# Attention outputs gathered by DMA into a model-dimension layout, half normalized in the tail, with a reordered lead

## The chip, the cores and the metric

The kernel runs on one core of a Trainium2 chip. The metric is the device time of one execution in microseconds (us), the median of several runs. Engines: TensorE (PE, its weight loads PEld), VectorE (DVE), ScalarE (ACT), GpSimd (POOL), SyncE (SP). SP, ACT and POOL each issue DMAs from their own queue; all DMAs move through the same 16 DMA engines.

## The reference

One cross-attention block and one mixture of experts, in float32:

```python
# x: 1024 queries x 128, ctx: 6404 keys x 128, H = 16 heads of width 8
q, k, v = proj(layernorm(x), Wq, bq), proj(ctx, Wk, bk), proj(ctx, Wv, bv)
logits = where(mask, -1e8, q @ k.T)          # mask True = key not allowed
attn = softmax(logits) @ v / sqrt(8)
x = x + attn @ Wo.T + bo
h = layernorm(x)
w = top-2 of softmax(h @ wr.T + rb), renormalized, over 7 experts
x = x + expert(h, shared) + sum_e w[e] * expert(h, e)   # silu(h@g.T)*(h@u.T) @ d, inner width 352
```

A query whose row of the mask allows no key gets the mean of the values.

## The kernel before

Keys are padded to 6656 columns in 26 blocks of 256. The mask is counted first (TensorE products with ones over six 1 MB pieces and a half one), and from it the kernel finds how many blocks hold an allowed key. Here five of them are worked on (`nblk` is 5): four at the tail, whose keys and values are made early, and one more in a short loop (L808 to L820 on PE).

Keys and queries are split into three bfloat16 parts. The part rows of the keys are written to a DRAM scratch `k_scr`, replicated, and loaded back by head into `k_buf`: rows 0 to 47 of each half are key parts, rows 48 to 50 (`MAX_ROW` to `MASK_ROW`) hold constant -1 for subtracting the running maximum, row 51 is the mask row. The tail part of the first two head pairs is loaded by four DMAs on ACT's queue (L642, semaphores `first_in`), the mask row by two on SP's (L312), and right after them SP loads the other 2.7 MB of the context (L317, `ctx_in`). That load is needed only for the sum over all context columns, from which the mean of the values is made: one ScalarE activation over 128x6656 elements with an accumulated output (L672, `csum`).

Attention has 16 stages (`NU`): stage u is head pair u // 2 and half u % 2 of the queries (c, 512 queries). A stage has five units, one per key block. In a unit TensorE makes scores with keys on partitions (L840), ScalarE takes their exponential (L681), TensorE multiplies them with the values (L884, in the bank `OB`). A ones column beside the values makes the ninth output row, the denominator. Four groups (2 heads x 2 key halves b) stand at partitions 0, 32, 64 and 96 of the bank, each 8 numerator rows and 1 denominator row. The row maxima are found one stage ahead: TensorE makes scores with queries on partitions (L864), VectorE reduces them (L1194), then once a stage reduces over blocks (L1199) and transposes (L1204), POOL splits the result in three (L534 to L540), SP stores it to DRAM (L356) and loads it back in another layout into `q_st` (L361, `max_in`), for which PE waits at the start of the stage. TensorE's program runs eight units (`full + LAG`) of maxima ahead before the first exponential. Twelve query selections (`select_late`, L754) are placed between these units; ScalarE evacuates them (L667, `q_late`), and a selection from the fifth on waits for an earlier evacuation. Only when all twelve are evacuated does PE begin stage 0. ScalarE has the `csum` activation (L672) between the last of them and the first exponential.

At a stage's end ScalarE copies the output bank to slot u of `o_sb` (L686, `o_evac`).

The tail: 64 TensorE products with the selection matrix `sel` (L1012) put 128 queries of two heads on partitions and sum the two key halves; VectorE normalizes (L1215 to L1227: flag of an empty row, denominator, reciprocal over 64 elements, product, mean of the values where empty), in two calls, one for each half c. PE transposes the result (L732), ACT and DVE evacuate it, PE multiplies it with `Wo` (L1032), DVE adds the residual (L1242) and does the second layernorm over 1024 elements a partition (L1106 to L1114; ACT takes the root, L616), PE transposes again (L732), the copies are evacuated (L706, L1247), and DVE splits them in a high and a low part (L1251 to L1254, `V_SPLIT`) while PE makes the router's logits (L1041). Then DVE splits the first expert's weights (L1263 to L1267), and PE begins the experts (L1057, L1068), four rounds of two experts.

SP's queue runs in program order: the rest of head pair 0 (`load_rest(0)`), a wait for it, head pair 1, six mask rows, then for each stage u the store and load of the maxima and, for even u, tail and rest of head pair u // 2 + 2; then both first experts' weights, then the others as the experts go on. Engines count their steps on `dve_step`, `act_step` and `pe_step`; most DVE steps of the tail wait for the one before.

## Time and profile before

| what | us |
|---|---|
| median of 3 runs | 458.64 (457.74 to 458.81) |
| profiled execution | 457.88 |
| its span, first to last instruction | 456.0 |
| PE busy, DVE busy, ACT busy, POOL busy | 382.0, 313.9, 236.7, 37.5 |
| mean granted clock | 0.913 |

The profiled execution is 1.88 us longer than its span. Busy times are sums over the whole span; a matmul's end is modelled, so they tell which engine works in a stretch and not how far it is from its peak. The chain of work that ended last is PE for 61% of the span, ACT 11%, issue 10%, DVE 9%, DMA 6%. A granted clock of 1.0 is TensorE's level of 2.4 GHz, 0.5 that of 1.2 GHz.

### The profile page before, as it was taken

To read this page: it belongs to the slowest core of one execution; us is meant where nothing else is said; L and a number is where in the kernel's file an instruction comes from. 1 tells how busy PE (TensorE), PEld (TensorE's weight loads), DVE (VectorE), ACT (ScalarE), POOL (GpSimd) and SP (SyncE) were. 2 spreads that over 40 slices of the span, in tenths; PEclk is the share of its full clock that TensorE was granted. 3 is DMA by queue.
4 is the path that set the end of the run, shared out by engine and by line. 5 is a ranking of instruction groups with operands and counts; after the bars stand their busy time and mean duration, and the time that the engine had idled before them with its cause. 6 is when DMAs were issued, how large, how long until landed. Compare 5 with 4: busy or idle time off the path is not lost.

```text
span 456.0 us, 8745 instructions
## 1 busy us (share of the span) xinstructions
PE 382.0 (84%) x2954; PEld 206.6 (45%) x2973; DVE 313.9 (69%) x428; ACT 236.7 (52%) x422; POOL 37.5 (8%) x104
## 2 busy tenths in 40 slices
PE   2695474899999999999999987994379999999996
PEld 1672121222222222222222211793368888888885
DVE  7743396699999999999999940006676465655743
ACT  1212137788898888888988888201014232233221
POOL 8702000000000000000000000000000000000000
PEclk9998596799999999999999999955558999999999
DMA  7994400000000000000000002000000110211101
GB/s 250 356 323 150 177 13 27 4 2 26 6 27 3 17 15 4 26 3 28 5 3 4 5 11 88 1 0 0 0 1 2 49 47 0 53 42 47 47 0 46
DMA packets 23279, 21.74 MB, mean 48 GB/s; under 512 B 5864, under 2 KB 20248, under 8 KB 23112
## 3 DMA queue, kind: packets, MB, share of 16 engines
q1 hardware_dynamic: 20912, 18.33, 13.2%
q10 hardware_dynamic: 2184, 2.26, 1.5%
q8 instruction: 23, 0.38, 0.4%
q0 software_dynamic: 144, 0.64, 0.3%
q14 instruction: 16, 0.13, 0.1%
HBM read 17.60 MB, written 3.52 MB: 46 GB/s over the span
## 4 chain that ended last, share of the span: by engine, by line
PE 61%; ACT 11%; issue 10%; DVE 9%; DMA 6%; ACTq 1%; DVEq 1%; SPq 0%
PE PS L1057 15%; PE PS L884 13%; ACT ctx_all L681 10%; PE PS L1068 9%; PE PS L840 9%; DMA k_buf<-in_mask 6%; PE PS L864 6%; PE PS L1012 4%; DVE tmp_b L1194 3%; PE PS L754 2%; PE PS L746 1%; PE PS L732 1%; PE PS L1032 1%; ACTq L694 1%; ACTq L680 1%
## 5 line engine op out<-in xcount | busy, mean ns | idle before, releaser
L1194 DVE TENSOR_REDUCE tmp_b<-PS 128x1024 f32 x160 | 187.4, 1219 | 25.5 <-PE PS L864 22.3
L681 ACT ACTIVATE ctx_all<-PS 128x512 f32<-128x512 f32 x320 | 166.7, 603 | 32.6 <-PE PS L840 32.6
L840 PE MATMUL PS<-q_st,k_buf 52*128 52x512 bf16 x320 | 93.5, 387 | 20.3 <-ACT ctx_all L681 19.3
L884 PE MATMUL PS<-ctx_all,v_all 128*9 128x512 f32 x640 | 84.3, 599 | 4.4 <-ACT ctx_all L681 3.8
L864 PE MATMUL PS<-k_buf,q_st 52*128 52x256 bf16 x640 | 65.7, 276 | 12.4 <-issue 8.0
L1057 PE MATMUL PS<-xn_parts,w_parts 128*128 128x512 f32 (+1 forms) x288 | 72.4, 408 | 1.1 <-DVE w_parts L1267 1.1
L840 PEld LDWEIGHTS PS<-q_st,k_buf 52*128 52x128 bf16 x320 | 23.8, 93 | 108.8 <-ACT ctx_all L681 85.2
L717 ACT ACTIVATE v_all<-PS 128x512 f32<-128x512 f32 (+1 forms) x48 | 28.6, 596 | 70.9 <-PE PS L1057 70.8
L1057 PEld LDWEIGHTS PS<-xn_parts,w_parts 128*128 128x128 f32 (+1 forms) x288 | 52.7, 186 | 15.7 <-issue 1.5
L1317 DVE TENSOR_TENSOR v_all<-v_all,PS 128x512 f32<-128x512 f32 (+1 forms) x48 | 32.6, 685 | 27.3 <-ACT v_all L717 27.2
L864 PEld LDWEIGHTS PS<-k_buf,q_st 52*128 52x128 bf16 x640 | 27.2, 95 | 48.8 <-DVE tmp_b L1194 28.0
L1068 PEld LDWEIGHTS PS<-w_dn,v_all 128*128 128x128 f32 (+1 forms) x384 | 44.7, 191 | 1.3
L1068 PE MATMUL PS<-w_dn,v_all 128*128 128x128 f32 (+1 forms) x384 | 44.8, 274 | 0.0
L1325 DVE SCALAR_TENSOR_TENSOR x_sb<-PS,w_cur,x_sb 128x128 f32<-128x128 f32 x64 | 18.0, 344 | 17.6 <-PE PS L1068 17.6
L1012 PE MATMUL PS<-sel,o_sb 128*128 128x18 f32 x128 | 22.2, 332 | 0.0
L1012 PEld LDWEIGHTS PS<-sel,o_sb 128*128 128x128 f32 x128 | 22.2, 276 | 0.0
L534 POOL CAST max_p<-maxT 128x32 bf16<-128x32 f32 x16 | 3.4, 209 | 204.0 <-DVE maxT L1204 204.0
L667 ACT ACTIVATE q_st<-PS,q_bias 128x512 bf16<-128x512 f32 x12 | 8.2, 687 | 20.7 <-PE PS L754 20.7
L884 PEld LDWEIGHTS PS<-ctx_all,v_all 128*9 128x9 f32 x640 | 9.5, 88 | 19.7 <-issue 14.9
L746 PE MATMUL PS<-ones,k_buf 128*128 128x1 fp8e4 x416 | 11.9, 165 | 4.7 <-DMA k_buf<-in_mask 4.7
L703 ACT ACTIVATE o_sb<-PS 128x512 f32<-128x512 f32 x1 | 0.6, 597 | 28.7 <-PE PS L732 28.7
L746 PEld LDWEIGHTS PS<-ones,k_buf 128*128 128x128 fp8e4 x416 | 11.6, 101 | 7.9 <-DMA k_buf<-in_mask 4.0
(153 smaller groups left out, 215.6 us busy)
## 6 DMA issues: line engine op xcount, KB each, us to landing
k_buf<-in_mask SPq DMA_DIRECT2D x6, 1024.0 KB, 10.2
w_gu<-in_gu SPq DMA_DIRECT2D x8, 352.0 KB, 2.9
ctx_all<-in_ctxT SPq DMA_DIRECT2D x1, 2688.0 KB, 11.8
k_buf<-k_scr SPq DMA_DIRECT2D x12, 102.0 KB
w_dn<-in_dn SPq DMA_DIRECT2D x8, 128.0 KB, 2.8
k_scr<-o_sb ACTq DMA_DIRECT2D x1, 768.0 KB, 7.8
k_scr<-w_gu POOLq DMA_DIRECT2D x1, 624.0 KB, 8.3
x_sb<-in_x SPq DMA_DIRECT2D x1, 512.0 KB, 4.6
```

The source lines that it names most:

```text
L681: nc.scalar.activation(prob[:, group, k, :], PS[:, banks[k], :], ACT.Exp).then_inc(exp_done, 1)
L717: nc.scalar.activation(sg[0:n, k % 3, :], PS[0:n, k % 3, :], ACT.Silu) \
L746: last = nc.tensor.matmul(PS[:, 0, t0 + t:t0 + t + 1], mask_f8[:, n % 3, j, t * KT:(t + 1) * KT], ones_8[:, :], start=j == 0, stop=j == QT ...
L840: last = nc.tensor.matmul(PS[:, banks[k], :], keys, q_st[rows_of(h), s, c * 512:(c + 1) * 512], start=True, stop=not masked)
L864: last = nc.tensor.matmul(PS[:, bank + h, t * BLK:(t + 1) * BLK], q_st[rows_of(h), s, q0:q0 + P], keys, start=True, stop=not masked)
L884: last = nc.tensor.matmul(PS[32 * g:32 * g + HW + 1, OB, :], values, prob[:, RING[u][n][1], 2 * b + h, :], start=False, stop=True, skip_gr ...
L1012: last = nc.tensor.matmul(PS[:, MB + (4 * c + j) // 2, o0:o0 + 18], o_sb[:, 2 * p + c, j * P:(j + 1) * P], sel[:, :, :].rearrange("p h w - ...
L1057: last = nc.tensor.matmul(PS[0:n, 3 * a + k % 3, :], w_parts[:, b, jw, a * I + o:a * I + o + n], xn_parts[:, jx, c * 512:(c + 1) * 512], s ...
L1068: last = nc.tensor.matmul(PS[:, 6 + c, t * P:(t + 1) * P], hid[0:n, c, ic, t * P:(t + 1) * P], w_dn[0:n, b, ic, :], start=ic == 0, stop=ic ...
L1194: nc.vector.tensor_reduce(max_all[:, bass.ds(it, 1), :] .rearrange("p n (h t) -> p (n h) t", h=2)[:, :, 2 * g:2 * g + 2], PS[:, bank:bank ...
L1317: nc.vector.tensor_tensor(hid[0:n, c, ic, :], sg[0:n, k % 3, :], PS[0:n, 3 + k % 3, :], ALU.mult).then_inc(hid_done, 1)
L1325: ins = nc.vector.scalar_tensor_tensor(tile, PS[:, 6 + c, t * P:(t + 1) * P], w_cur[:, b, 4 * c + t:4 * c + t + 1], tile, ALU.mult, ALU.add)
```

## The change

**Tail.** `o_sb` becomes a ring of 8 slots (`RINGS`). For each stage eight DMAs from SBUF to SBUF (`gather_heads`) copy the four groups of 8 numerator rows into `gath[:, b, c, :]` at partitions s*16 + h*8, that is, with the model dimension on partitions, and each denominator row, broadcast to 8 partitions, into `gath[:, 2 + b, c, :]`. SP issues them for stage u - 2 after the maxima and key loads of stage u, for stage 14 between the two first weight loads, for stage 15 half on SP and half on ACT. The gathered stages hold numerator and denominator as 128 x 512 for each query half. `normalize(c)` works in that layout; POOL adds the numerators of the two key halves and the mean for empty rows. The transposition before `Wo` falls away, since the product takes `attT` directly; `Wo`, residual and the layernorm sums are done by halves, c = 0 before `normalize(1)`. The mean of the values is one product with a 128x1 right side at the start of the last stage. The weight split of the first expert moves ahead of `normalize(0)`. ACT loads the root's table ahead.

`gather(u)` waits for `o_evac` of stage u and calls `gather_heads`. `layernorm_sums` is the layernorm's six steps up to the root, now on 512 elements a call; `layernorm_scale` is the reciprocal of the root and the product, on 1024.

**Lead.** The three constant rows and the 48 key rows of the first loads are separate DMAs; the constant ones go ahead of the wait for the stored keys. The context load goes to ACT's queue behind the key rows. The `csum` activation and a first exponential (for its table) go before the twelve late evacuations, and the wait of SP for `load_rest(0)` with `load_rest(1)` goes behind the maxima of stage 0. POOL makes no `sel`.

```diff
+RINGS = 8
-        o_sb = sb("o_sb", [P, NU, 512])
+        stage_out = sb("stage_out", [P, 2 * RINGS, 512])
+        o_sb = stage_out[:, 0:RINGS, :]
+        gath = stage_out[:, RINGS:2 * RINGS, :].rearrange("p (n c) q -> p n c q", c=QC)
+        attT = tmp_a[:, :, :].rearrange("p t d -> p (t d)")
+        den1 = tmp_b[:, :, :].rearrange("p t d -> p (t d)")
...
+        def gather_heads(queue, u, heads):
+            s, c = divmod(u, QC)
+            for h in heads:
+                rows = slice(s * 2 * HW + h * HW, s * 2 * HW + (h + 1) * HW)
+                for b in range(2):
+                    r0 = 32 * (2 * h + b)
+                    queue.dma_start(gath[rows, 2 + b, c, :],
+                                    o_sb[r0 + HW:r0 + HW + 1, u % RINGS, :].unsqueeze(1)
+                                    .to_broadcast([1, HW, 512])).then_inc(o_taken[u % RINGS], 16)
+                    queue.dma_start(gath[rows, b, c, :], o_sb[r0:r0 + HW, u % RINGS, :]) \
+                        .then_inc(o_taken[u % RINGS], 16)
@@ sync
             load_mask_row(0)
-            sp.dma_start(ctx_all[:, 0:TAIL0 - BLK], ctxT[:, 0:TAIL0 - BLK]).then_inc(ctx_in, 16)
...
             load_rest(0)
-            passed(k_rest_in, nblk * 32)
-            load_rest(1)
             for u in range(1, 4):
                 load_mask_row(u)
             for u in range(NU):
...
+                if u == 0:
+                    passed(k_rest_in, nblk * 32)
+                    load_rest(1)
                 if c == 0 and s + 2 < NS:
...
                     load_rest(s + 2)
+                if u >= 2:
+                    gather(u - 2)
             load_expert(0, 0)
+            gather(NU - 2)
             load_expert(1, 1)
+            gather(NU - 1, (0,))
@@ gpsimd
+            for c in range(QC):
+                for n in range(c, RINGS, QC):
+                    pool.wait_ge(o_taken[n], 2 * 16 * 8)
+                nc.gpsimd.tensor_tensor(gath[:, 0, c, :], gath[:, 0, c, :], gath[:, 1, c, :], ALU.add) \
+                    .then_inc(num_sum, 1)
+                pool.wait_ge(num_sum, c + 1)
+                pool.wait_ge(dve_step, V_NONE[c])
+                nc.gpsimd.tensor_tensor(gath[:, 0, c, :], gath[:, 0, c, :], gath[:, 3, c, :], ALU.add) \
+                    .then_inc(num_ready, 1)
@@ scalar
+            act.wait_ge(neg_stored, 16)
+            act.wait_ge(consts, N_CONST)
+            for s in range(2):
+                for h in range(2):
+                    act.dma_start(k_buf[h * HALF + MAX_ROW:h * HALF + MASK_ROW, s, TAIL0:TP],
+                                  k_scr[2 * s + h, MAX_ROW:MASK_ROW, TAIL0:TP]).then_inc(first_in[s], 16)
...
-                    act.dma_start(k_buf[h * HALF:h * HALF + MASK_ROW, s, TAIL0:TP],
-                                  k_scr[2 * s + h, :, TAIL0:TP]).then_inc(first_in[s], 16)
+                    act.dma_start(k_buf[h * HALF:h * HALF + MAX_ROW, s, TAIL0:TP],
+                                  k_scr[2 * s + h, 0:MAX_ROW, TAIL0:TP]).then_inc(first_in[s], 16)
+            act.dma_start(ctx_all[:, 0:TAIL0 - BLK], ctxT[:, 0:TAIL0 - BLK]).then_inc(ctx_in, 16)
...
+            act.wait_ge(ctx_in, 17)
+            act.wait_ge(ctx_copied, nblk)
+            act.wait_ge(k_mm, nblk)
+            nc.scalar.activation(ctx_all[:, :], ctx_all[:, :], ACT.Copy, accum_out=csum[:, :]).then_inc(csum_done, 1)
+            act.wait_ge(csum_done, 1)
+            nc.scalar.activation(st8[:, 5, 0:1], zeros_b[:, 0:1], ACT.Exp).then_inc(exp_warm, 1)
             for n in range(QC * (NP - 2)):
...
-            act.wait_ge(ctx_in, 17)
-            act.wait_ge(ctx_copied, nblk)
-            act.wait_ge(k_mm, nblk)
-            nc.scalar.activation(ctx_all[:, :], ctx_all[:, :], ACT.Copy, accum_out=csum[:, :]).then_inc(csum_done, 1)
-            act.wait_ge(csum_done, 1)
...
                 act.wait_ge(pv_done, nblk * (u + 1) + EB)
+                if u >= RINGS:
+                    act.wait_ge(o_taken[u % RINGS], 16 * 8)
...
+            act.wait_ge(o_evac, NU)
+            gather_heads(act, NU - 1, (1,))
+            nc.scalar.activation(st8[:, 5, 0:1], zeros_b[:, 0:1], ACT.Sqrt).then_inc(root_warm, 1)
@@ tensor
+            for c in range(QC):
+                pe.wait_ge(dve_step, V_ATT[c])
+                for t in range(4):
+                    q0 = c * 512 + t * P
+                    last = nc.tensor.matmul(PS[:, 2 + c, t * P:(t + 1) * P], attT[:, q0:q0 + P], wo_sb[:, :],
+                                            start=True, stop=True)
                 step(last)
-            pe.wait_ge(o_evac, NU - 2)
-            gather_outputs(0, range(NP - 1))
-            gather_outputs(1, range(NP - 1))
-            pe.wait_ge(o_evac, NU)
-            gather_outputs(0, range(NP - 1, NP))
-            gather_outputs(1, range(NP - 1, NP))
-            pe.wait_ge(dve_step, V_ATT)
-            for c in range(QC):
-                transpose_tiles(tmp_a, c, c)
...
@@ vector
+            for n in range(2):
+                dve.wait_ge(o_taken[n], 2 * 16 * 8)
             split_weights(0, 48, None)
+            dve.wait_ge(mean_mm, 1)
+            step(nc.vector.tensor_scalar(v_mean[:, :], PS[:, MB, 0:1], 1.0 / T, None, ALU.mult))
+            def normalize(c):
+                for n in range(c, RINGS, QC):
+                    dve.wait_ge(o_taken[n], 2 * 16 * 8)
+                total = den1[:, c * 512:(c + 1) * 512]
+                step(nc.vector.tensor_tensor(gath[:, 2, c, :], gath[:, 2, c, :], gath[:, 3, c, :], ALU.add))
+                step(nc.vector.scalar_tensor_tensor(gath[:, 3, c, :], gath[:, 2, c, :], 0.0,
+                                                    v_mean[:, :].to_broadcast([P, 512]), ALU.is_equal, ALU.mult))
+                step(nc.vector.scalar_tensor_tensor(total, gath[:, 2, c, :], 0.0, gath[:, 2, c, :],
+                                                    ALU.is_equal, ALU.add))
+                step(nc.vector.reciprocal(total, total))
+                dve.wait_ge(num_ready, c + 1)
+                step(nc.vector.tensor_tensor(attT[:, c * 512:(c + 1) * 512], gath[:, 0, c, :], total, ALU.mult))
+            def add_attention(c):
+                rows = slice(4 * c, 4 * c + 4)
+                flat = acc[:, rows, :].rearrange("p t d -> p (t d)")
+                dve.wait_ge(pe_step, 8 + c)
+                step(nc.vector.scalar_tensor_tensor(flat, PS[:, 2 + c, :], float(HW) ** -0.5, flat, ALU.mult, ALU.add))
+                layernorm_sums(acc, rows)
+            normalize(0)
+            dve.wait_ge(acc_ready, 1)
+            add_attention(0)
+            normalize(1)
+            add_attention(1)
+            layernorm_scale(4)
```

## Rows read from the trace of the kernel before

**Rows 1.** windows: length, busy PE, PEld, DVE, ACT, POOL, clock, DMA share, GB/s

```profile
44.30:51.40 7.10, 0.00 (x0) 0.00 (x0) 0.00 (x0) 0.01 (x1) 1.73 (x3) 0.56 0.87 335
51.40:80.30 28.90, 18.75 (x109) 5.30 (x111) 21.66 (x20) 15.29 (x16) 0.91 (x4) 0.80 0.09 25
80.30:288.50 208.20, 188.72 (x1526) 52.77 (x1542) 177.69 (x173) 174.17 (x335) 13.64 (x60) 0.99 0.06 15
288.50:339.50 51.00, 33.67 (x178) 32.42 (x178) 21.08 (x43) 4.57 (x6) 0.00 (x0) 0.56 0.00 0
339.50:456.00 116.50, 112.57 (x672) 96.51 (x672) 66.90 (x157) 33.95 (x53) 0.00 (x0) 0.97 0.11 33
```

**Rows 2.** timeline of the lead, 33 to 84 us; start, length, engine, line

```profile
33.85 1.55 ACTq L642 DMA_DIRECT2D k_buf<-k_scr  x4
...
34.48 2.34 POOL L454 TENSOR_TENSOR x_sb<-x_sb,bo_sb 128x1024 f32<-128x1024 f32 x1 [13.96 <-DVE bo_sb L1148]
...
41.09 0.51 SPq L317 DMA_DIRECT2D ctx_all<-in_ctxT  x1
...
51.46 0.61 PE L864 MATMUL PS<-k_buf,q_st 52*128 52x256 bf16 x4 [8.02 <-issue]
...
73.13 5.74 ACT L672 ACTIVATE ctx_all<-ctx_all 128x6656 f32<-128x6656 f32 x1
...
73.33 0.39 PE L840 MATMUL PS<-q_st,k_buf 52*128 52x512 bf16 x2 [0.49 <-issue]
...
78.97 1.28 ACT L681 ACT_TABLE_LOAD   x1
...
83.56 2.35 DVE L1194 TENSOR_REDUCE tmp_b<-PS 128x1024 f32 x2 [7.08 <-PE PS L864]
```

**Rows 3.** the chain that ended last, two places in the attention loop

```profile
101.33 1.23 DVE tmp_b L1194
...
127.14 1.23 DVE tmp_b L1194
```

**Rows 4.** timeline of the end of attention and the tail, 269 to 340 us

```profile
269.21 0.52 SPq L356 DMA_DIRECT2D m_scr<-max_p  x1
...
271.41 0.58 SPq L361 DMA_DIRECT2D q_st<-m_scr  x2
...
276.90 0.60 ACT L686 ACTIVATE o_sb<-PS 128x512 f32<-128x512 f32 x1
...
286.28 2.20 PE L884 MATMUL PS<-ctx_all,v_all 128*9 128x512 f32 x16
...
288.73 22.19 PE L1012 MATMUL PS<-sel,o_sb 128*128 128x18 f32 x128
...
330.72 1.23 DVE L1114 TENSOR_TENSOR tmp_b<-tmp_b,st 128x1024 f32<-128x1024 f32 x1
...
334.92 3.55 PE L1041 MATMUL PS<-wr_sb,o_sb 128*128 128x7 f32 x16 [0.94 <-DVE o_sb L1247]
...
339.54 5.91 PE L1057 MATMUL PS<-xn_parts,w_parts 128*128 128x512 f32 x13 [1.07 <-DVE w_parts L1267]
```

**Rows 5.** DMA issues of the page: KB each, median us to landing

```profile
w_gu<-in_gu SPq DMA_DIRECT2D x8, 352.0 KB, 2.9
ctx_all<-in_ctxT SPq DMA_DIRECT2D x1, 2688.0 KB, 11.8
```

**Rows 6.** issue of the mask rows: ns min/median/max on SyncE's queue

```profile
L312 SPq DMA_DIRECT2D k_buf<-mrow_bf x8: 798/806/998, 39.2 to 63.3; - x8
```

**Rows 7.** groups by line and form, 286 to 345 us: busy, mean ns

```profile
L1032 PE MATMUL PS<-wo_sb,o_sb 128*128 128x128 f32 x16 | 3.8, 429 | 0.9 <-DVE o_sb L1237 0.9
...
L1227 DVE TENSOR_TENSOR tmp_a<-tmp_a,tmp_b 128x512 f32<-128x512 f32 x2 | 1.4, 692 | 0.1
...
L1217 DVE RECIPROCAL v_all<-v_all 128x64 f32<-128x64 f32 x2 | 1.1, 554 | 0.1
...
L1113 DVE RECIPROCAL st<-st 128x8 f32<-128x8 f32 x1 | 0.2, 203 | 0.3 <-ACT st L616 0.3
```

173 lines of the change are left out of this document (65 added, 108 removed).

## The prediction

> **What bounds the kernel now.** I read the busy time by stretch first, to see which stage has which limit [rows 1]. The attention loop takes 208.2 us with DVE busy for 177.7, PE for 188.7 and ACT for 174.2; the tail between attention and experts takes 51.0 us at a mean clock of 0.56 with DVE busy for 21.1 of them; the experts take 116.5 us, PE-bound. Then the timeline of the lead [rows 2]: two places where nothing is bounded by arithmetic. PE stands still for 8.02 us up to 51.46, while the DMA engines are 0.87 busy at 335 GB/s [rows 1], which is the context load that SP issued at 41.09. And ACT sums the context for 5.74 us from 73.13 and then loads a table for 1.28, to 80.25, while PE has had the first scores since 73.33; DVE meets this as 7.08 us of idleness up to 83.56. The chain shows the rhythm of attention: the same instruction recurs at 101.33 and 127.14, two stages, so 12.9 us a stage [rows 3]. Last, the tail: the values end at 288.48 (286.28 + 2.20), the selection products then hold PE for 22.19 us, and the experts begin at 339.54, 51.06 us after the values [rows 4].
>
> **The lead, part by part.** (a) The sum and the table load leave the place ahead of the first exponential. The exponentials can begin at about 73.7, behind the scores at 73.33, so 6.5 us are free for them; for DVE the idle time goes, 7.1 us [rows 2]. I take 7.0. What hides the 7.0 us of ACT work is the stretch in which ACT waits: 44.30 to 51.40 has 0.01 us of ACT work [rows 1].
>
> (b) The context load is issued by ACT behind its four key loads, at 33.85 + 1.55 = 35.4 in place of 41.09, 5.5 us sooner [rows 2]. Landing takes 11.8 us [rows 5], so it lands at about 47.4 and the sum ends at 53.2, the table load at 54.6. If PE's 8.02 us are a wait behind that traffic (10.4 us lay between its issue and 51.46), PE would start at 46 if nothing else held it; I take 47.5, since PE's earlier work ends at 43.44 and its wait is for something that takes time unloaded too. That is 4.0 us, from 0 to 5.5. (c) The price of (a): a late selection from the fifth on waits for an evacuation that now stands behind the sum. The fifth came about 7 us after PE's start, so at 54.4 in place of a first evacuation done at 55.3: 0.8 us. If the load lands later, the late selections slip with it until (b) is gone, not further than about (a) alone. Lead: 7.0 + 4.0 - 0.8 = 10.2 us gained, from 6 to 12.
>
> (d) The split first loads, SP's moved wait for `load_rest(0)` and POOL's `sel` cost or give nothing: the first loads went out 10 us before PE's wait begins, and head pair 1 is first read in the third unit of stage 0, over 5 us after it is now loaded. Four more DMAs of ACT lie in its wait for the values.
>
> **The attention loop.** SP gets eight DMAs a stage. Its cycle has 2.20 us from the store of the maxima to their load, and 0.58 us for two loads, 0.29 each [rows 4]. Eight more cost 0.35 each, gaps included, 2.8 us, if they are like those; the mask rows with 52 pieces cost 0.81 [rows 6], an upper bound of 6.5 us. Both fit into 12.9 [rows 3] beside the key loads of every second stage. They stand behind the maxima of their stage, and the next maxima come a stage later, so PE's wait for `max_in` sees nothing. ACT's new wait on the ring is for a gather six stages back. Cost: 0, at most 0.3 a stage from added traffic.
>
> **The tail, step by step.** Times here are on the clock of before; the lead's gain moves all of them.
> 1. Gather of stage 13 from 272.0 (271.41 + 0.58) [rows 4], 2.8 us; three weight loads at some 0.47 each, 1.4 us, to 276.2; stage 14 is evacuated at 277.5 (276.90 + 0.60) [rows 4]; its eight issues end at 280.3. Landing: 2.2 us from issue, as the maxima's store [rows 4] (the weights' 2.9 [rows 5] is the bound above): 282.2.
> 2. `split_weights(0)` was what the first expert waited for last (L1267 [rows 4]); now it is in DVE's idle time before 282.
> 3. `normalize(0)`: a two-input instruction over 512 elements takes 0.69 [rows 7], 0.72 with its gap; four of them. The reciprocal is not of that kind: 554 ns for 64 elements and 203 for 8 [rows 7], so 6.3 ns an element, and 512 take 0.55 + 448 x 6.3 ns = 3.35, 3.4 with gap. Sum 6.3: it ends at 288.5, just when PE has finished the values. POOL's additions (2.34 us for 1024 elements [rows 2], so 1.2 each) lie under the reciprocal.
> 4. Product with `Wo` for c = 0: 8 records of 429 ns at half clock, some 1.9 us [rows 7]; at the full clock that PE has there, half: 288.7 to 289.9.
> 5. `add_attention(0)`: five instructions over 512 elements and two small ones (0.2): 4.0, to 293.9. Meanwhile stage 15, evacuated 0.6 after the values, at 289.1, is gathered on two queues and lands at 292.5: 1.4 us to spare.
> 6. `normalize(1)`: 6.3, to 300.2. 7. Product: PE has been idle, so half clock, 2.0, to 302.2. 8. `add_attention(1)`: 4.1, to 306.3. 9. Root, reciprocal, scaling: 0.2 + 0.3 + 1.3, 1.8, to 308.1. 10. From the end of the scaling (331.95) to the end of the router's products (338.47) lay 6.5 us [rows 4], and they remain; without the weight split these products are what PE waits for: 314.6, and 314.7 with the issue.
> The experts start 314.7 - 288.5 = 26.2 us after the values in place of 51.06: 24.8 gained. The experts begin at half clock as before and then run as before.
>
> Of step 3 the Trainium skill, page "VectorE: DVE Perf Modes", section "Walkthrough: the 8-slice pipeline in each mode", says that a reciprocal is an iterative divide with a repeat count of 8. By an estimate from it and the page's 0.96 GHz that is 8.3 ns an element, 4.3 us for 512, and the sum would be 0.9 us worse; this case's rows give 6.3 ns, and they decide.
>
> Bounds of the tail: issues of 0.81 + 0.05 us instead of 0.35 put stage 13's gather to 278.9, the weights to 280.3 and stage 14's last landing to 289.0, and everything behind it 7 us later, since `normalize(0)` is then in full on the path; a reciprocal at one element per ns as other instructions would give 2.7 back (the rows speak against it); landings of 2.9 cost nothing, since 1.4 are to spare at stage 15.
>
> **Sum.** 10.2 + 24.8 = 35.0. Span 456.0 - 35.0 = 421.0, execution 457.88 - 35.0 = 422.9; the median of the runs is 0.76 above the profiled one, so 423.6, in round numbers 424.
>
> **Rivals.**
> A. PE's 8.02 us don't come from the context load, or the sum waits for a late landing and holds the selections until (b) is used up. For it: nothing in the trace names what PE waits for. Against: full DMA traffic for just that time, and it ends shortly after it. Then only 7.0 is gained in the lead: 458.64 - 31.8 = 427. Chance 0.2.
> On this the Trainium skill, page "Runtime: NRT & Kernel Launch", section "Instruction fetch mechanics", says that code comes by DMA in blocks and that a taken branch out of the window forces a fetch; PE branches just there. By that rule the start would be the branch plus a fetch: it moves if the fetch queued behind the context, which I hold for likelier, and doesn't if it takes 8 us by itself, which is rival A. No row here separates the two.
> B. The gather's issues cost what the mask rows' do, and stage 14's is late: 458.64 - 35.0 + 7 = 431. For it: a broadcast source. Against: 8 pieces, not 52. Chance 0.1.
> C. The added SBUF traffic or the ring's wait costs some 0.3 us a stage: 16 x 0.3 = 5, 429. Nothing in the profile speaks for it except that three engines are near 90% busy. Chance 0.08.
> D, the other side: SP's queue becomes the bound of attention and `max_in` is late in each stage. SP's work in two stages without gathers is about 7.7 us (two stores and loads 5.6, key loads 2.1); with 16 issues of d it exceeds 25.8 from d = 1.13 us. To lose the 35 us in seven such pairs needs 16d = 23.1, d = 1.44: then 459, above it slower. Rows 4 and 6 have 0.29 and 0.81. Chance 0.02.
> E. TensorE, idle more than before in the tail, comes to its full clock later in the experts than before: at most some 3 us of it, 427, inside the range. Chance 0.03.
>
> **How the numbers follow.** The forecast has 0.57 and its own range is 419 to 427 (lead 6 to 12 with reciprocals and landings as said). The range 418 to 431 takes in A, E, C and half of B; what is left out is some 0.15. A measurement of this kernel tells about 0.3% from no change, 1.4 us. All cases but D are far below: faster 0.96, same 0.01, slower 0.03 (D and what I don't see).
>
> **What would show it.** Right: an exponential at about 70 and no ACT sum between last evacuation and first exponential; the first maxima's product (L864 before) at 46 to 48; 12.9 us between stages; reciprocals of 3.35 us over 512 elements; the half c = 0 normalized when the values end; experts 26 us after the values. Wrong: that product still at 51; DVE waiting in `normalize(0)` for a gather; DMA issues of the gather near 0.8 us; `max_in` as what ends PE's waits in attention.

## The result, and the profile after

The changed kernel took 431.28 us (median of four runs, 429.25 to 433.04) beside 458.73 us for the kernel before on the same chip (four runs): a ratio of 0.940, 95% interval 0.935 to 0.945, so 27.4 us faster. The forecast was 424 with a range of 418 to 431: the sign and four fifths of the gain came as forecast, but 7.3 us are missing, and the median lies just outside the range. The same kernel run once more later gave 429.66 us (429.35 to 431.49), inside it. Of the experiments below, e7 and e8 have one run each that was over 1.5% above the fastest of its kernel, and the ratios leave those two out.

The profiled execution of the changed kernel took 429.25 us, with a span of 427.5 us, so it gained 28.63 against the 457.88 of before where the sum had 35.0. Its busy time by stretch, with the columns of [rows 1]:

```profile
45.20:49.60 4.40, 0.00 (x0) 0.00 (x2) 0.00 (x0) 4.25 (x1) 1.02 (x2) 0.50 0.24 57
49.60:71.20 21.60, 17.71 (x106) 5.00 (x107) 18.42 (x18) 11.21 (x17) 0.91 (x4) 0.87 0.08 19
71.20:278.90 207.70, 191.64 (x1552) 52.48 (x1548) 184.30 (x181) 174.24 (x335) 15.40 (x61) 1.00 0.13 26
278.90:311.10 32.20, 9.53 (x41) 8.57 (x41) 23.56 (x29) 4.17 (x6) 4.67 (x3) 0.58 0.03 4
311.10:427.50 116.40, 111.67 (x673) 95.63 (x673) 66.96 (x157) 33.84 (x53) 0.00 (x0) 0.98 0.11 33
```

The loop from first exponential to last values takes 207.7 us in place of 208.2 and the experts 116.4 in place of 116.5: the change did next to nothing there. The stretch between them went from 51.0 to 32.2, where 26.2 was forecast. The rest of the gain is in when the loop starts, which the timeline of the lead and the end of the values show:

```profile
35.66 0.45 ACTq L680 DMA_DIRECT2D ctx_all<-in_ctxT  x1
...
39.05 1.87 SPq L332 DMA_DIRECT2D k_buf<-mrow_bf  x2
...
45.35 5.75 ACT L704 ACTIVATE ctx_all<-ctx_all 128x6656 f32<-128x6656 f32 x1 [1.21 <-DMA ctx_all<-in_ctxT]
...
49.60 0.61 PE L905 MATMUL PS<-k_buf,q_st 52*128 52x256 bf16 x4 [6.30 <-issue]
...
71.20 4.45 ACT L719 ACTIVATE ctx_all<-PS 128x512 f32<-128x512 f32 x8 [0.57 <-PE PS L881]
...
276.69 2.19 PE L925 MATMUL PS<-ctx_all,v_all 128*9 128x512 f32 x16
```

Against [rows 2, 4]: the sum runs at 45.35 instead of 73.13, the first product of the maxima (L905, L864 before) starts at 49.60 instead of 51.46, the first exponential at 71.20 instead of 80.27, and the values end at 278.88 instead of 288.48. TensorE's start moved by 1.9 us only. The chain of waits (the work that ended last, followed back) shows what TensorE stood still for: a transfer, and then 4.38 us of "issue", that is, of nothing that the profile names.

```profile
40.12 5.10 DMA k_buf<-mrow_bf
45.22 4.38 issue
49.60 0.61 PE PS L905 x4
...
91.63 1.23 DVE tmp_b L1231
117.44 1.23 DVE tmp_b L1231
```

The last two lines are the rhythm of [rows 3]: 25.8 us for two stages, as before. The same chain through the end of attention, where it now leads over SyncE's queue:

```profile
262.49 0.72 SPq L301
...
268.27 0.44 SPq L402
...
269.74 0.71 SPq L301
...
274.78 2.02 DMA stage_out<-stage_out
276.92 0.70 DVE stage_out L1268
277.65 1.66 DVE stage_out L1269
...
280.06 3.36 DVE tmp_b L1274
...
284.19 2.09 PE PS L1063 x8
...
291.16 0.70 DVE stage_out L1269
```

The gather of stage 13 (from 262.49) holds the queue until the expert weights at 268.27, these until stage 14's gather at 269.74, whose last issue is at 274.78. So the half `c = 0` could be normalized from 276.92 only, and was finished at 284.13, 5.25 us after the values. GpSimd's first addition for each half, from the timeline:

```profile
276.96 1.78 POOL L622 TENSOR_TENSOR stage_out<-stage_out 128x512 f32<-128x512 f32 x1 [17.68 <-DMA stage_out<-stage_out]
...
285.52 1.26 POOL L622 TENSOR_TENSOR stage_out<-stage_out 128x512 f32<-128x512 f32 x1 [4.38 <-DMA stage_out<-stage_out]
```

What one issue of the gather costs, from the line of its broadcast copies (duration min/median/max in ns); the plain copies of the same gather (L304) have the same median, 672:

```profile
L301 SPq DMA_DIRECT2D stage_out<-stage_out x62: 672/672/1279, 96.7 to 281.0; - x62
```

And the page's line of the context load, that answers to [rows 5]:

```profile
ctx_all<-in_ctxT ACTq DMA_DIRECT2D x1, 2688.0 KB, 9.7
```

### The profile page after: what moved, and what is told of

Read it like the earlier page. It is cut to its first block, busy times and chain, and to the rows that moved or that the text cites. A ratio compares the mean times of both kernels' runs of the same rounds, so it can differ in the third digit from the quotient of the medians.

```text
span 427.5 us, 8626 instructions
## 1 busy us (share of the span) xinstructions
PE 358.6 (84%) x2837; PEld 181.2 (42%) x2837; DVE 318.2 (74%) x419; ACT 236.5 (55%) x423; POOL 42.0 (10%) x103
## 4 chain that ended last, share of the span: by engine, by line
PE 56%; DVE 13%; issue 9%; DMA 9%; ACT 7%; SPq 3%; DVEq 1%; ACTq 1%; POOL 0%; POOLq 0%
PE PS L1088 15%; PE PS L925 11%; PE PS L1099 10%; PE PS L881 9%; ACT ctx_all L719 6%; DMA k_buf<-in_mask 6%; PE PS L905 6%; DVE tmp_b L1231 5%; DVE tmp_b L1274 2%; PE PS L795 2%; SPq L301 1%; DMA k_buf<-mrow_bf 1%; SPq L304 1%; PE PS L787 1%; PE PS L934 1%
## 5 line engine op out<-in xcount | busy, mean ns | idle before, releaser
L881 PE MATMUL PS<-q_st,k_buf 52*128 52x512 bf16 x320 | 92.1, 383 | 14.2 <-ACT ctx_all L719 13.2
L905 PE MATMUL PS<-k_buf,q_st 52*128 52x256 bf16 x640 | 64.9, 274 | 12.0 <-issue 6.3
L1088 PE MATMUL PS<-xn_parts,w_parts 128*128 128x512 f32 (+1 forms) x288 | 71.5, 404 | 0.9 <-DVE v_all L1351 0.9
L905 PEld LDWEIGHTS PS<-k_buf,q_st 52*128 52x128 bf16 x640 | 26.6, 94 | 48.1 <-DVE tmp_b L1231 29.6
L925 PEld LDWEIGHTS PS<-ctx_all,v_all 128*9 128x9 f32 x640 | 9.5, 88 | 19.6 <-issue 14.5
L1063 PE MATMUL PS<-wo_sb,tmp_a 128*128 128x128 f32 x16 | 4.2, 441 | 15.8 <-DVE tmp_a L1276 15.8
L787 PEld LDWEIGHTS PS<-ones,k_buf 128*128 128x128 fp8e4 x416 | 11.5, 101 | 8.4 <-DMA k_buf<-in_mask 4.1
L1249 DVE TENSOR_SCALAR stage_out<-w_gu 128x704 int32<-128x704 int32 x8 | 4.1, 517 | 14.0 <-DMA w_dn<-in_dn 14.0
L795 PE MATMUL PS<-stage_out 128*128 128x512 bf16 x32 | 11.8, 458 | 0.0
(149 smaller groups left out, 207.8 us busy)
## 6 DMA issues: line engine op xcount, KB each, us to landing
k_buf<-in_mask SPq DMA_DIRECT2D x6, 1024.0 KB, 10.2
```

Of the source, the lines that this page charges most:

```text
L787: last = nc.tensor.matmul(PS[:, 0, t0 + t:t0 + t + 1], mask_f8[:, n % 3, j, t * KT:(t + 1) * KT], ones_8[:, :], start=j == 0, stop=j == QT ...
L795: last = nc.tensor.matmul(PS[:, bank, :], q_sel[j][:, p, :], q_parts[:, j, c * 512:(c + 1) * 512], start=j == 0, stop=j == PARTS - 1)
L881: last = nc.tensor.matmul(PS[:, banks[k], :], keys, q_st[rows_of(h), s, c * 512:(c + 1) * 512], start=True, stop=not masked)
L905: last = nc.tensor.matmul(PS[:, bank + h, t * BLK:(t + 1) * BLK], q_st[rows_of(h), s, q0:q0 + P], keys, start=True, stop=not masked)
L925: last = nc.tensor.matmul(PS[32 * g:32 * g + HW + 1, OB, :], values, prob[:, RING[u][n][1], 2 * b + h, :], start=False, stop=True, skip_gr ...
L1088: last = nc.tensor.matmul(PS[0:n, 3 * a + k % 3, :], w_parts[:, b, jw, a * I + o:a * I + o + n], xn_parts[:, jx, c * 512:(c + 1) * 512], s ...
```

## The experiments

The theory after the first look had four parts. (1) TensorE's start waits for the mask row and then for code behind a jump: the usual path is the second side of its branch (`If` the mask is general, else the usual path), so TensorE has to jump over the first side. (2) The tail waits for gather issues that cost 0.72 us where 0.35 was taken. (3) GpSimd's sum of the numerators slows a VectorE instruction that runs beside it. (4) The products with `Wo` run at half the clock because TensorE was idle before them. The rivals: the start waits for the context load or a fixed time; the tail is late because the landings are slow; 1.65 us is the instruction's own time; the clock is low there anyway.

What all kernels gave; the kernel before took 459.77, 458.59 and 459.36 us in the three groups (e1 to e4, e5 to e8, e9 to e12). "To experts" is from the end of the values to the first expert's product.

```
                       us      ratio [95%]            PE start  1st exp.  values end  to experts
before (its profile)   458.7                            51.46     80.27     288.48      51.06
after                  431.28  0.940 [0.935, 0.945]     49.60     71.20     278.88      32.22
e1 same kernel again   429.66  0.935 [0.931, 0.940]     49.55     71.44     279.13      32.20
e2 lead alone          450.13  0.979 [0.975, 0.983]     49.60     71.63     280.41      51.94
e3 branch swapped      426.71  0.927 [0.923, 0.931]     46.86     67.95     277.93      31.01
e4 gathers on GpSimd   426.14  0.928 [0.924, 0.933]     49.45     71.78     280.06      28.20
e5 sum behind mask     429.50  0.938 [0.934, 0.941]     49.26     70.88     278.57      30.65
e6 context on SyncE    432.88  0.944 [0.941, 0.948]     51.20     74.01     282.18      32.01
e7 zeros in the tail   428.60  0.936 [0.931, 0.940]     49.40     71.80     279.95      30.40
e8 e3 + e4 + e5        424.64  0.924 [0.920, 0.929]     46.13     67.45     277.29      29.24
e9 sum late again      439.33  0.956 [0.953, 0.960]     49.56     77.93     293.65      28.09
e10 no branch          425.68  0.927 [0.924, 0.930]     45.70     66.29     276.18      30.77
e11 e4 + e5 + e7       425.53  0.926 [0.922, 0.930]     50.08     71.36     281.39      26.17
e12 e3 + e4 + e5 + e7  423.62  0.922 [0.917, 0.928]     46.28     68.12     275.88      28.76
```

**The same kernel again (e1).**

> The changed kernel, unedited, as the measure for the other runs on the same chip. Its profiled span was 427.5 us and its runs 429.3 to 433.0. Expected: median 429 to 433, experts beginning 32.2 us after the last values product. If the spread of the runs comes from the chip and not from the program, the median is again some 2 us above the fastest run.

429.66 us, 1.6 below the first four runs. Runs of one kernel differ by 1 to 6 us and the ratio's interval is 2 us to either side, so the single edits below are read in their profiles first, and in their times second.

**The lead alone (e2).** The kernel before, with the edits of the lead and nothing of the gather:

```
-            sp.dma_start(ctx_all[:, 0:TAIL0 - BLK], ctxT[:, 0:TAIL0 - BLK]).then_inc(ctx_in, 16)
...
+            act.dma_start(ctx_all[:, 0:TAIL0 - BLK], ctxT[:, 0:TAIL0 - BLK]).then_inc(ctx_in, 16)
...
+            nc.scalar.activation(st8[:, 5, 0:1], zeros_b[:, 0:1], ACT.Exp).then_inc(exp_warm, 1)
             for n in range(QC * (NP - 2)):
```

> The lead of the change alone, on the kernel before, its tail untouched. Theory (the two parts add): the values end 9.6 us earlier, as in the changed kernel, at about 278.9, the tail stays at 51.1 us, and the time is 458.7 - 9.6 = 449.1. Rival (the tail's layout or the ring takes part in the lead's gain): the values end elsewhere by more than 1 us and the time differs from 449 by more than 1.5.

450.13 against 459.77, 9.6 gained; the values end 8.1 earlier than before. The whole change gained 30.1 in the same group, so the gather brings the other 20.5. Its profile has the start at 49.60 and the first exponential at 71.63, both within 0.2 us of e1's. The values end at 280.41, 1.5 us later than the expectation's 278.9, which allowed 1. Against e1 it is 1.3, and 1.1 of that is in the loop, where this run's granted clock was 0.61 up to 80.4 us and e1's was full. So the lead's gain doesn't need the gather's edits and isn't hurt by them.

**The branch swapped (e3).**

```
-            with pe.If(general > 0):
-                general_path()
-            with pe.Else():
-                usual_path()
+            with pe.If(general < 1):
+                usual_path()
+            with pe.Else():
+                general_path()
```

> The usual path stands first behind TensorE's branch, the general path in the else part, nothing else. Theory (code fetch after a taken branch): of the 4.38 us between the landing of the mask row at 45.2 and the first maxima product at 49.6 nearly all is the fetch of code behind the branch; with the usual path next in line the product starts at 45.5 to 46.5. The fifth late selection then waits for the first evacuation behind the context sum (53.3), so 3 to 4 us are won in all: values end at 275 to 276, time 427.5. Rival (PE waits there for a DMA or another engine): the start stays at 49.6 and the time at 431.

426.71. TensorE starts 0.72 us after the mask row's landing in place of 4.4, the profile now names the mask row as what it waited for, and the first exponential comes 3.5 us earlier than in e1:

```profile
46.86 0.61 PE L905 MATMUL PS<-k_buf,q_st 52*128 52x256 bf16 x4 [2.75 <-DMA k_buf<-mrow_bf]
```

The values end 1.2 earlier only. The loop took 210.0 us in place of 207.7, and two stretches of it were below the full clock in this run (0.66 from 71 to 76 us and 0.57 from 266 to 270, where e1 had 1.00).

**The context load back on SyncE's queue (e6).**

```
             load_mask_row(0)
+            sp.dma_start(ctx_all[:, 0:TAIL0 - BLK], ctxT[:, 0:TAIL0 - BLK]).then_inc(ctx_in, 16)
...
-            act.dma_start(ctx_all[:, 0:TAIL0 - BLK], ctxT[:, 0:TAIL0 - BLK]).then_inc(ctx_in, 16)
```

> The changed kernel with the context load back on SyncE's queue, behind the mask rows, as before the change; everything else as changed. If the context load ahead of the mask row is what made the mask row take 5.1 us to land (against some 3.5 before) and so took 2 us of the 4 expected at TensorE's start: the mask row lands by 43.0. But the code of the branch is then fetched beside the context load, as in the kernel before: by the theory that the fetch is what TensorE waits for, its first matmul starts at 51 to 52 as in before, and the sum of the context, at about 51, is late as well; values end 1.5 to 2.5 us later, time 431.5. If instead TensorE's start follows the mask row alone by a fixed 4.4 us, it starts at 47.5 and the time is 427.7.

432.88. From its timeline: TensorE stands for 7.47 us, and no transfer that it needs ends that wait:

```profile
40.82 0.51 SPq L337 DMA_DIRECT2D ctx_all<-in_ctxT  x1
...
51.20 0.61 PE L905 MATMUL PS<-k_buf,q_st 52*128 52x256 bf16 x4 [7.47 <-issue]
51.43 5.75 ACT L704 ACTIVATE ctx_all<-ctx_all 128x6656 f32<-128x6656 f32 x1 [7.08 <-DMA ctx_all<-in_ctxT]
```

The start is back at 51.2, as by theory (1), and not at 47.5, where a fixed time behind the mask row would put it: the last of the mask row's 130 packets had moved by 41.7 us, and TensorE's earlier work ended at 43.73. The wait that is 4.4 us beside light traffic (57 GB/s) is 7.5 while the context load has the DMA engines (345 GB/s from 43.7 to 51.2). The sum starts at 51.43, after TensorE, and the first exponential is 2.57 us later than in e1, 0.92 more than TensorE's start explains (1.65): here the late selections do wait behind the sum.

**No branch (e10).** TensorE's general path is left out, which other masks would need.

```
-            with pe.If(general > 0):
-                general_path()
-            with pe.Else():
-                usual_path()
+            usual_path()
```

> The changed kernel with TensorE's general path and the branch left out: TensorE always runs the usual path, which the inputs here take. Left out is only what other masks would need. If the 4.4 us between the mask row's landing and TensorE's first matmul are the fetch of the code behind a jump: the first matmul starts within 0.6 us of the landing (near 45.8), as with the usual path in the taken side, but without the second fetch that the run with all three edits showed at the end of that side (2.4 us of TensorE waiting for nothing). Alone the end of the values is what the swap gave, 277 to 278, and the time 426.7, since the normalization covers that second fetch. If the 4.4 us come from reading the register or from the semaphores, the start stays at 49.5 and the time at 429.7.

425.68. The chain now has 0.54 us between the landing and the start:

```profile
40.83 4.33 DMA k_buf<-mrow_bf
45.16 0.54 issue
45.70 0.39 PE PS L905 x4
```

So the 4.4 us are neither the semaphores nor a fixed delay after the transfer: without the jump they are gone. That they are a fetch of code is borne out by the DMA queues. In the changed kernel a 16 KB packet of the queue of instructions (q8) moves just before TensorE starts. The window 47.1 to 48.2 us has it (packets, MB, share of 16 engines):

```profile
q8 instruction: 1, 0.02, 5.5%
```

In the kernel before and in each run with the jump at the start, such a packet ends 1.4 to 1.5 us before the first product: at 48.15 in the changed kernel, at 49.7 in e6, at 49.9 in the kernel before. In e3 and e10 this queue moves nothing between the mask row's landing and TensorE's start.

**The gathers shared with GpSimd's queue (e4).** GpSimd issues all of stage 13's gather and half of stage 14's, on semaphores of their own.

```
-                if u >= 2:
+                if u >= 2 and u < NU - 1:
                     gather(u - 2)
-            gather(NU - 2)
+            gather(NU - 2, (0,))
...
+            pool.wait_ge(o_evac, NU - 2)
+            gather_heads(nc.gpsimd, NU - 3, (0, 1), pool_taken[0])
+            pool.wait_ge(o_evac, NU - 1)
+            gather_heads(nc.gpsimd, NU - 2, (1,), pool_taken[1])
```

> GpSimd's queue issues the eight DMAs of stage 13 and half of those of stage 14 (with semaphores of their own), SyncE the other half. Theory (the tail's miss is SyncE's queue: eight issues at 0.72 us for stage 13, then the weights, then eight for stage 14, last landing 276.9): the last landing comes at about 273, normalize of the first half ends at 280.5 in place of 284.1, and the experts begin 28.5 us after the values in place of 32.2: time 427.5. Rival (the landing of small copies inside SBUF is what is slow, not their issue): the first half is normalized no earlier than 283 and the time stays within 1 us of the changed kernel's.

426.14, 3.5 below e1. From its timeline, an issue of GpSimd, VectorE's first normalizing steps and the first product with `Wo`:

```profile
269.87 0.50 POOL L306 DMA_DIRECT2D stage_out<-stage_out  x1
...
273.55 0.69 DVE L1280 TENSOR_TENSOR stage_out<-stage_out 128x512 f32<-128x512 f32 x1 [3.29 <-DMA stage_out<-stage_out]
273.57 1.79 POOL L634 TENSOR_TENSOR stage_out<-stage_out 128x512 f32<-128x512 f32 x1 [2.22 <-DMA stage_out<-stage_out]
274.28 1.64 DVE L1281 SCALAR_TENSOR_TENSOR stage_out<-stage_out,v_mean 128x512 f32<-128x512 f32 x1
...
280.81 1.16 PE L1075 MATMUL PS<-wo_sb,tmp_a 128*128 128x128 f32 x8 [0.75 <-DVE tmp_a L1288]
```

The normalization starts 6.5 us before the end of the values in place of 2.0, and the product follows the values after 0.75 us and takes 1.16: the full clock that the prediction had taken. The experts follow 28.20 us after the values, 4.0 sooner.

**GpSimd's sum behind the masking step (e5).**

```
+                pool.wait_ge(dve_step, V_NONE[c])
                 nc.gpsimd.tensor_tensor(gath[:, 0, c, :], gath[:, 0, c, :], gath[:, 1, c, :], ALU.add) \
                     .then_inc(num_sum, 1)
                 pool.wait_ge(num_sum, c + 1)
-                pool.wait_ge(dve_step, V_NONE[c])
```

> The changed kernel, with GpSimd's sum of the two numerators (1.78 us for the first half, 1.26 for the second) moved behind VectorE's masking step, so that it no longer runs at the same time as VectorE's 128x512 scalar_tensor_tensor. The changed kernel's run had that instruction at 1.65 us in the first half, where GpSimd was running, and at 0.69 in the second, where it was not. If the two engines slow each other: 0.69 us in both halves, GpSimd's sum about 1.26, experts some 1.0 us earlier after the end of the values, time 428.7 against 429.7. If the 1.65 us is something of the first half's own (its operand v_mean, or transfers that still land): it stays at 1.65 and the time stays too.

```profile
277.33 0.69 DVE L1269 SCALAR_TENSOR_TENSOR stage_out<-stage_out,v_mean 128x512 f32<-128x512 f32 x1
...
278.19 1.68 POOL L623 TENSOR_TENSOR stage_out<-stage_out 128x512 f32<-128x512 f32 x1 [19.23 <-DVE stage_out L1269]
...
282.91 1.48 PE L1063 MATMUL PS<-wo_sb,tmp_a 128*128 128x128 f32 x8 [4.35 <-DVE tmp_a L1276]
```

The 1.65 us is 0.69 once GpSimd's sum isn't under way when the instruction begins, so theory (3) holds; GpSimd's own sum still takes 1.68, beside VectorE's next instruction, which stays at 0.69. The order matters: in the changed kernel the addition before it (L1268) began 0.04 us ahead of GpSimd's sum and took 0.69 beside it, and L1269, which began while that sum ran, took 1.65. It is as if the two took turns; no run tests that by itself. The experts follow 30.65 us after the values in place of 32.20: 0.96 from this, and 0.60 from a product that came 0.95 us sooner after TensorE's last work and was partly at the full clock. The median, 429.50, doesn't show it.

**Zeros for TensorE in the tail (e7).**

```
+            def fill(n):
+                for _ in range(n):
+                    nc.tensor.matmul(PS[:, MB + 1, :], zeros_b[:, 0:P], zeros_b[:, :], start=True, stop=True)
             for c in range(QC):
+                fill((20, 20)[c])
                 pe.wait_ge(dve_step, V_ATT[c])
...
+            fill(10)
             pe.wait_ge(dve_step, V_XN2)
```

> The changed kernel, with matmuls of zeros that nobody reads put into TensorE's idle stretches of the tail: 20 of 128x512 bf16 ahead of each of the two Wo products and 10 ahead of the transposes. Nothing is left out of the output. It measures the term of the prediction that took the first Wo product at the full clock (1.2 us; it took 2.08 at half). If the clock fell because TensorE had been idle: the first product takes 1.2 us, the second 1.2 to 2.1, the transposes 1.1 instead of 1.97; experts 0.9 to 3 us earlier after the values, time 427 to 429. If the clock is low there for another reason: the products stay at 2.08 and the time at 429.7 or, if the zeros delay a product, above it.

428.60. The two products and the transposes behind them:

```profile
285.24 1.16 PE L1068 MATMUL PS<-wo_sb,tmp_a 128*128 128x128 f32 x8 [0.87 <-DVE tmp_a L1282]
...
296.87 2.08 PE L1068 MATMUL PS<-wo_sb,tmp_a 128*128 128x128 f32 x8 [6.16 <-DVE tmp_a L1282]
...
304.91 1.09 PE L773 MATMUL PS<-ident,tmp_b 128*128 128x128 f32 x8 [1.89 <-DVE tmp_b L1156]
```

The first product, 0.87 us behind work, has the full clock; the second, after 6.16 us of idleness, has not; the transposes, 1.89 us behind, have it again. So theory (4) holds for these three, with 1.8 us in the tail: 30.40 us to the experts in place of 32.20. e11 and e12 below set limits to it.

**Three edits together (e8).**

> The changed kernel with three edits together: the usual path in the taken side of the branch (426.71 alone), the last gathers shared with GpSimd's queue (426.14 alone), and GpSimd's sum behind VectorE's masking step (about 1.0). If they stand for three separate parts of the 7 us that were missing, they add: 3.0 + 3.5 + 1.0 = 7.5 under 429.7, so 422.2, which is the predicted 424 less the 1.8 that better than predicted means. If the branch and the gather gains are the same slack counted twice (both only bring the last landing nearer to the end of the values), it is 425 or more.

424.64, where 422.2 was expected. The chain of waits shows what was left out:

```profile
276.24 1.05 PE PS L937 x8
277.29 2.40 issue
279.69 1.96 PE PS L1075 x8
```

VectorE had finished the half at 275.70 and the values ended at 277.29, but TensorE starts the product only 2.40 us later and then at 1.96 us. The usual path is now the first side of the branch, and at its end TensorE jumps over the second. In the same stretch, 277 to 279.6 us, the queue of instructions has one packet (packets, MB, share of 16 engines):

```profile
q8 instruction: 1, 0.02, 2.4%
```

Between 279.5 and 281.5 us of e4, around its end of the branch, no packet moves on any queue. In e3 the fetch was there as well (one packet, begun between 277.2 and 278.2 us), hidden under a normalization that still ran. The packet again ends 1.5 us before the product, here and in e12. The swap moves the jump rather than removing it.

**The sum late again (e9).** The changed kernel with this block moved behind the late selections:

```
             act.wait_ge(k_mm, nblk)
             nc.scalar.activation(ctx_all[:, :], ctx_all[:, :], ACT.Copy, accum_out=csum[:, :]).then_inc(csum_done, 1)
             act.wait_ge(csum_done, 1)
             nc.scalar.activation(st8[:, 5, 0:1], zeros_b[:, 0:1], ACT.Exp).then_inc(exp_warm, 1)
```

> The changed kernel with the sum of the context and the table load behind the late selections again, ahead of the first exponential, as in the kernel before; the transfers and the rest as changed. It measures term (a) of the prediction by itself: 5.75 us for the sum and 1.28 for the table. If all of it is on the path, the first exponential and the end of the values are 7.0 us later and the time is 436.7. In the run where only the context load was put back, the values ended 3.3 us later than in the changed kernel and 6.3 earlier than before; if that 6.3 is all the place of the sum is worth (the late selections, which now wait behind the sum, giving 0.7 back), it is 436.0. A rival: the late selections end before the maxima of stage 0 anyway, so that part of the 7 us is hidden; 434 or less.

439.33, 9.7 above e1, more than any theory had. The first exponential is 6.49 us later, which is the term; the loop behind it is 8.0 longer than in e1, with the clock at half in two stretches of it. Its windows (columns as in [rows 1]):

```profile
80.00:85.00 5.00, 4.51 (x25) 1.70 (x28) 3.10 (x4) 2.30 (x5) 0.46 (x2) 0.50 0.01 3
...
276.00:280.00 4.00, 2.78 (x16) 0.46 (x13) 0.00 (x0) 2.68 (x5) 0.00 (x0) 0.50 0.54 149
...
288.00:293.60 5.60, 5.34 (x25) 0.64 (x21) 4.18 (x3) 2.07 (x4) 1.26 (x1) 0.50 0.00 0
```

From the evacuation of stage 14 to that of stage 15 17.35 us passed (276.37 to 293.72) against 11.64 in e1, at half the clock throughout. The values end 14.5 us later than in e1, and as the normalization was long done, 4.1 come back in the tail. As a measurement of the sum alone this run is spoiled.

**The tail's edits together (e11), and all of them (e12).** Both have no zeros ahead of the first product, 34 ahead of the second and 10 ahead of the transposes.

> The changed kernel with the last gathers shared with GpSimd's queue, GpSimd's sum behind the masking step, and matmuls of zeros in TensorE's idle stretches (none ahead of the first Wo product, which follows the values at once here; 34 ahead of the second, 10 ahead of the transposes). The branch as changed. If the three parts are separate: 426.1 from the gathers, less 0.75 by which the normalization still ended after the values, less 0.9 for the second product at the full clock and 0.9 for the transposes: 423.6. If 34 zeros run at half the clock (0.43 us each, 14.6 us against 10.5 idle) they delay the product by some 4 us: 427 or more.

425.53: 1.9 above what was expected. This run's values end at 281.39, 2.3 later than in e1, with TensorE's start at 50.08 and a granted clock of 0.57 from 75 to 79 and from 270 to 274 us. Its tail:

```profile
287.80 0.69 DVE L1286 TENSOR_TENSOR stage_out<-stage_out 128x512 f32<-128x512 f32 x1 [1.19 <-DMA stage_out<-stage_out]
...
294.11 2.08 PE L1080 MATMUL PS<-wo_sb,tmp_a 128*128 128x128 f32 x8 [4.29 <-DVE tmp_a L1294]
...
302.15 1.09 PE L785 MATMUL PS<-ident,tmp_b 128*128 128x128 f32 x8 [3.15 <-DVE tmp_b L1168]
```

The second product was expected at the full clock and ran at half, 4.29 us behind the zeros; the transposes had the full clock. And with the first half done in time the second one waits 1.19 us for stage 15's gather, which the prediction had landing 1.4 us early. So the experts follow 26.17 us after the values, which is the prediction's 26.2, by two departures that cancel, 1.2 us for that wait against 0.9 for the transposes.

> As the run before it, with the usual path in the taken side of the branch as well. It tells which side of the branch is the better place once nothing covers a fetch at its end. By the traces so far the swap starts TensorE 3.3 us earlier and then costs 2.4 us at the first Wo product: net 0.9 us under the run before it, 422.7. If the fetch at the end is hidden or smaller: 421. If the second fetch also lowers the granted clock for the products: same as the run before it or slower.

423.62, 6.0 below e1 and the fastest kernel of the study, clearly faster than both kernels; its values end at 275.88. Its interval overlaps e11's, so which side of the branch is better once the fetch at the end is exposed isn't settled by the times. By the two profiles TensorE starts 3.8 us earlier and the first exponential comes 3.2 earlier, against 2.6 us more from the values to the experts: 2.3 of waiting and a first product at 2.08 in place of 1.16, less what the other steps gave back. Of the 5.5 us by which e12's values end before e11's, the other 2.3 are clock, full throughout its loop (207.8 us against 210.0). Its second product took 1.55 us after 2.69 us of idleness, and its transposes had half the clock:

```profile
298.33 1.97 PE L785 MATMUL PS<-ident,tmp_b 128*128 128x128 f32 x8 [2.52 <-DVE tmp_b L1168]
```

TensorE had stood idle for less time before them than in e11 (2.52 against 3.15 us), and they still ran at half. So the idle time just before a product doesn't alone decide its clock.

## Why the prediction was wrong in size

On the profiled execution 35.0 us were to be gained and 28.6 were. The step that failed most is step 1 of the tail: it took an issue of the gather at 0.35 us, and one took 0.72, which made stage 14's gather 4.3 us late. Two of the prediction's own signs of being wrong came with it, VectorE waiting in `normalize(0)` for a gather (2.84 us), and issues of 0.67 to 0.72 us, close to the 0.8 that it named. Step by step:

**(a), the sum and the table load: right.** 7.0 was taken, 6.2 with the 0.8 of (c) off; behind TensorE's start the first exponential gained 7.21 (80.27 to 71.20 is 9.07, less 1.86). e9 has 6.49 for moving the sum back.

**(b), TensorE's start: failed, 1.9 in place of 4.0.** "PE would start at 46 if nothing else held it; I take 47.5, since ... its wait is for something that takes time unloaded too" was the right picture with the size guessed. Two things stood in it. The mask row, issued at 39.05, now queues behind the context load and lands at 45.22, together with it: from 39 to 43.2 us only the context load's queue moved packets, at 440 GB/s. And behind that comes the jump's fetch, 4.4 us beside light traffic, which no row of before gave by itself: the 8.02 are the same fetch beside the context load. e3 and e10 remove it (0.72 and 0.54 left) and e6 puts the traffic back (7.47). Rival A's first half, that the 8.02 us don't come from the context load, is half right: they are a fetch, 4.4 us of it there without the load, and the load made it longer. The numbers lie between the forecast and it.

By the Trainium skill, page "Runtime: NRT & Kernel Launch", section "Instruction fetch mechanics", a taken branch out of the window forces a fetch of code by DMA. The runs agree: without the jump 0.54 us are left of 4.38, and the jump at the end of e8's branch costs 2.40. By the same rule e8's cost could have been foreseen.

**(c), the price of (a): nothing, 0.8 forecast.** The context landed at 45.3 rather than 47.4, since ACT's load took 9.7 us and not 11.8, so the sum was over (51.1) before the late selections came. In e6, where the sum starts behind TensorE, the term is there with 0.92 us. (a), (b), (c) and 0.5 from the loop give 9.6 of the 10.2 for the lead.

**The attention loop: right.** 12.9 us a stage and no `max_in` wait, although one issue costs 0.72 and not 0.35 us. SyncE's queue had room for it in the loop (rival D, and C, are out), and none at its end.

**Step 1 of the tail, the issues: failed, 4.3 us.** This is the largest part. Rival B had the right step: it took 0.86 us an issue with its gap, and 0.72 were measured. Its reason, a broadcast source, is not borne out, since the plain copies cost the same 0.67 as the broadcast ones. "Eight more cost 0.35 each" was read from the two issues that load the maxima from DRAM. Sixteen issues at 0.72 are 11.5 us where 5.6 were taken; 1.3 of the difference was absorbed, since by the forecast the queue would have waited that long for stage 14's evacuation (276.2 to 277.5), and the last landing came some 0.5 sooner after the end of its issue. The last gather landed 2.0 us before the end of the values in place of 6.3. e4 takes most of it back. That the median lies at rival B's 431 is chance: that number had a loss of 7 us by late gathers alone.

**Step 3, the normalization: 0.96 too short.** The reciprocal took 3.35 us, exactly as worked out from two points. The working laid GpSimd's additions "under the reciprocal" and did not see that the first of them would run beside a VectorE instruction that it slows from 0.69 to 1.65. e5 shows it. The 3.35 us are the forecast's own value; the other one that it weighed, 4.3 us, would have made the sum 1.8 us worse and not 0.9, since both halves' reciprocals are on the path.

**Step 4, the first product: 0.9 too short, by consequence.** "At the full clock that PE has there" held only if it followed the values at once. As steps 1 and 3 made it 5.3 us late, it ran at half the clock, 2.08 us in place of 1.2. e4 and e7 have 1.16.

**Steps 5 to 10: right in sum.** From the end of the first product (286.27) to the experts 24.8 us passed, as the steps had it (289.9 to 314.7). One margin in them was wrong and hidden: stage 15's gather was to land 4.0 us after the values, 1.4 before it is needed, and GpSimd's addition that waits for it began 6.6 after them (285.52), with issues of 0.67 to 0.73 us on both queues and 1.54 for ACT's first. The late first half covered that. Had stage 14 come in time, some 1.2 us would have been lost here, as e11 shows.

4.3 + 0.96 + 0.9 are 6.2, of 6.0 missing in the tail; 0.6 is missing in the lead. The median then lay 2.0 above the profiled execution and not 0.76, which is another 1.3: 7.3 us together with rounding. The range was too narrow because it took "half of B" as its end and the failures were not exclusive: a late gather brings its clock penalty with it.

## What to carry to other kernels

Price a DMA issue from an issue of the same kind, source, destination and shape, on the same queue, and where there is none let the dearer row be the forecast once the issues stand on the path. Work that is to hide under another engine's must be finished early enough to keep TensorE running, or its delay is paid twice, once as time and once as clock. If an engine waits for nothing that the profile shows just behind a branch, look at the queue of instructions in that window, ask which side of the branch the usual case is on, and remember that the jump at the end of the first side costs as well unless something covers it.

## What the runs showed of the hardware

- A small copy inside SBUF (8 rows of 512 elements, plain or broadcast) costs 0.67 us to issue on SyncE's queue (0.72 with its gap), against 0.28 for the loads of the maxima there; 0.50 on GpSimd's; on ACT's 0.69 to 0.73, and 1.54 for the first.
- With a jump TensorE started 4.4 us after the last thing that it needed beside light DMA traffic and 7.5 us after its own last work beside a load at 345 GB/s, and the jump at the end of a branch's first side cost 2.3 to 2.4. Straight on it was 0.5 to 0.7. The first product comes 1.4 to 1.5 us after the end of a 16 KB packet on the queue of instructions.
- The mask row's two transfers, issued on SyncE's queue from 39.05 us on, moved no packet before 43.2 us while 2.7 MB issued before them on ACT's queue had the DMA engines; in e6, without that load ahead (first issue at 38.9), all had moved by 41.7.
- VectorE's scalar_tensor_tensor over 128x512 fp32 elements in SBUF (its second operand a broadcast column) took 0.69 us alone and 1.65 where it began while GpSimd's tensor_tensor ran; GpSimd's took 1.78 there and 1.26 alone. Where VectorE's instruction began first (L1268, L1272), it kept its 0.69 and only GpSimd was slower (1.68 to 1.78).
- The granted clock fell for short stretches at places that differ from run to run, and the loop's length follows them. With no such stretch it took 207.7 us (the changed kernel, e1, e5, and 207.8 in e12), with one between 70 and 80 us 208.2 to 208.3 (e4, e6, e7), with a second between 264 and 274 us 209.8 to 210.0 (e3, e8, e10, e11). That is as much as a single edit here is worth. In e9 the clock stayed at half for the last 19 us of attention. What decides when it falls stays open.
